# Graph attention and a mixture of experts: filler matmuls, bounds one expert at a time, reciprocal roots by Ln, Exp and Newton

### What is the reference?

```python
def _L0_gnn_ref(h, adj, W, a):
    Wh = jnp.matmul(h, W)
    e = jnp.matmul(Wh, a[:D]) + jnp.swapaxes(jnp.matmul(Wh, a[D:]), 1, 2)
    e = jnp.where(e > 0, e, 0.2 * e)
    e = jnp.where((adj > 0)[None, :, :], e, -jnp.inf)
    return jax.nn.elu(jnp.matmul(jax.nn.softmax(e, axis=-1), Wh))

def _L0_ffn_ref(x, Wg, bg, W1, b1, W2, b2):
    gate_scores = jnp.einsum('bsd,ed->bse', x, Wg) + bg
    topk_scores, topk_idx = jax.lax.top_k(gate_scores, 2)
    topk_probs = jax.nn.softmax(topk_scores, axis=-1)
    combine = jnp.sum(topk_probs[..., None] * jax.nn.one_hot(topk_idx, 8), axis=-2)
    out = jnp.zeros_like(x)
    for e in range(8):
        h = jax.nn.relu(jnp.einsum('bsd,hd->bsh', x, W1[e]) + b1[e])
        y = jnp.einsum('bsh,dh->bsd', h, W2[e]) + b2[e]
        out = out + combine[..., e:e + 1] * y
    return out

x = x + _L0_gnn_ref(_layernorm(x), adj, W, a)
x = x + _L0_ffn_ref(_layernorm(x), Wg, bg, W1, b1, W2, b2)
```

### What does the change do?

There are four parts. TensorE gets matmuls whose results nobody reads: 3 ahead of the transposes of the softmax, 8 ahead of those of the second norm, and 21 behind the last step. The power -0.5 on GpSimd becomes Ln and Exp with a scale of -0.5 on ScalarE (with its function table chosen at the start) and one Newton step of three operations on VectorE. The weights are split in the eight steps of a loop that now starts with step 8 instead of 6, one expert in each. SyncE and ScalarE load the bounds of one expert at a time, and ScalarE sends the pad of the next expert's list at the start of each expert instead of seven pads ahead of the first.

```diff
+FILL_STEP, FILL_NORM, FILL_TABLE = 3, 8, 21
 by_steps
-            for t in range(6):
+            for t in range(E):
                 at(t)
-            with eng.Fori(3, GROUPS // 2) as m:
+            with eng.Fori(E // 2, GROUPS // 2) as m:
 SyncE
-            bounds = block_bounds(sp)
-            sp.wait_ge(pad0_out, 16)
+            bounds = [0, block_bound(sp, 0)]
             with sp.Fori(0, bounds[1]) as i:
...
+                sp.wait_ge(pad0_out, 16)
                 load_block(own * GROUP, i)
-            sp.wait_ge(pads_out, 16 * (E - 1))
...
             for e in range(1, E):
+                bounds.append(block_bound(sp, e))
+                sp.wait_ge(pads_out, 16 * e)
 GpSimd
-                nc.gpsimd.tensor_tensor(rstd1[:, BATCHES[b], :], var1[:, BATCHES[b], :], minus_half[:, 0:n, :], ALU.pow
-                                        ).then_inc(rstd1_ok, 1)
...
-                    nc.gpsimd.tensor_tensor(rstd2[:, :], var2[:, :], minus_half[:, 0, :], ALU.pow).then_inc(rstd2_ok, 1)
 ScalarE
+            nc.scalar.preload_act_table_set("natural_log_exp_and_others")
+            def first_root(b):
+                n = BATCHES[b].stop - BATCHES[b].start
+                act.wait_ge(var1_ok, b + 1)
+                if b > 0:
+                    act.wait_ge(rstd1_ok, b)
+                nc.scalar.activation(log_v[:, 0:n, :], var1[:, BATCHES[b], :], ACT.Ln).then_inc(log1_ok, 1)
+                act.wait_ge(log1_ok, b + 1)
+                nc.scalar.activation(root[:, 0:n, :], log_v[:, 0:n, :], ACT.Exp, scale=-0.5).then_inc(root1_ok, 1)
 (step, between gap_e and hrelu)
+                if gx is not None:
+                    act.wait_ge(var2_ok, gx + 1)
+                    nc.scalar.activation(log2_v[:, :], var2[:, :], ACT.Ln).then_inc(log2_ok, 1)
+                    act.wait_ge(log2_ok, gx + 1)
+                    nc.scalar.activation(root2[:, :], log2_v[:, :], ACT.Exp, scale=-0.5).then_inc(root2_ok, 1)
 (step, at its end)
-                if not isinstance(t, int) and q == 0:
-                    high_halves(m - 3)
-                if isinstance(t, int) and GROUPS <= t < GROUPS + 3:
-                    high_halves(t - GROUPS + 5)
+                if isinstance(t, int) and t + 1 < len(BATCHES):
+                    first_root(t + 1)
+                if not isinstance(t, int):
+                    high_halves(2 * m + (q - E))
 (behind the steps)
-            bounds = block_bounds(act)
+            act.wait_ge(table_ok, 1)
...
-            for e in range(1, E):
-                n = act.value_load(count_i[0:1, e:e + 1], min_val=0, max_val=TOKENS)
-                act.dma_start(slots[bass.ds(n + e * CAP, GROUP), :].rearrange("(p s) r -> p s r", s=SUB),
-                              pad_rows[:, :, :]).then_inc(pads_out, 16)
+            bounds = [0]
             for e in range(E):
+                bounds.append(block_bound(act, e))
+                if e + 1 < E:
+                    n = act.value_load(count_i[0:1, e + 1:e + 2], min_val=0, max_val=TOKENS)
+                    act.dma_start(slots[bass.ds(n + (e + 1) * CAP, GROUP), :].rearrange("(p s) r -> p s r", s=SUB),
+                                  pad_rows[:, :, :]).then_inc(pads_out, 16)
                 with act.Fori(bounds[e], bounds[e + 1]) as i:
 VectorE (the second norm's root; the first norm's, first_rstd, has the same three operations)
-                    dve.wait_ge(rstd2_ok, gx + 1)
+                    dve.wait_ge(root2_ok, gx + 1)
+                    nc.vector.tensor_tensor(square2[:, :], root2[:, :], root2[:, :], ALU.mult).then_inc(square2_ok, 1)
...
+                    nc.vector.scalar_tensor_tensor(square2[:, :], square2[:, :], -0.5, var2[:, :], ALU.mult, ALU.mult
+                                                   ).then_inc(square2_ok, 1)
...
+                    nc.vector.scalar_tensor_tensor(rstd2[:, :], square2[:, :], 1.5, root2[:, :], ALU.add, ALU.mult).then_inc(rstd2_ok, 1)
...
-                if not isinstance(t, int) and q == 1:
-                    low_halves(m - 3)
-                if isinstance(t, int) and GROUPS < t < GROUPS + 4:
-                    low_halves(t - GROUPS + 4)
+                if not isinstance(t, int):
+                    low_halves(2 * m + (q - E))
 TensorE
+            def fill(tile, n):
+                for _ in range(n):
+                    nc.tensor.matmul(tiles(tile), ident_b[:, :], mask_b[:, :, :], start=True, stop=True)
...
+                    fill(ps_tp, FILL_STEP)
                     for j in range(SUB):
                         pe.wait_ge(exp_ok, SUB * g1 + (j + 1))
...
+                    fill(ps_t3, FILL_NORM)
                     for j in range(SUB):
                         pe.wait_ge(xn2_ok, SUB * gx + (j + 1))
...
             by_steps(pe, step)
+            pe.wait_ge(table_ok, 1)
+            pe.wait_ge(z_ok, GROUPS)
+            fill(ps_z, FILL_TABLE)
             bounds = block_bounds(pe)
```

More of the change, by code:

```diff
@@ L88, in gnn_moe_kernel @@
         ones_b = sb("ones_b", [P, P], BF16)
-        minus_half = sb("minus_half", [P, BATCH, SUB])
+        log_v = sb("log_v", [P, BATCH, SUB])
+        root = sb("root", [P, BATCH, SUB])
+        square = sb("square", [P, BATCH, SUB])
         act_scratch = sb("act_scratch", [P, 1])
@@ L122, in gnn_moe_kernel @@
         shift = sb("shift", [P, SUB])
+        log2_v = sb("log2_v", [P, SUB])
+        root2 = sb("root2", [P, SUB])
+        square2 = sb("square2", [P, SUB])
         xn1 = sb("xn1", [P, SUB, D])
@@ L228, in gnn_moe_kernel @@
         rstd1_ok = sem("rstd1_ok")
+        log1_ok = sem("log1_ok")
+        root1_ok = sem("root1_ok")
+        square1_ok = sem("square1_ok")
+        log2_ok = sem("log2_ok")
+        root2_ok = sem("root2_ok")
+        square2_ok = sem("square2_ok")
         rstd2_ok = sem("rstd2_ok")
@@ L331, in by_steps, with block_bound @@
                 at(t)
+        def block_bound(eng, e):
+            return eng.value_load(until_i[0:1, e:e + 1], min_val=1, max_val=TOKENS * 2 // GROUP + E)
         def block_bounds(eng):
             eng.wait_ge(table_ok, 1)
-            return [0] + [eng.value_load(until_i[0:1, e:e + 1], min_val=1, max_val=TOKENS * 2 // GROUP + E)
-                          for e in range(E)]
+            return [0] + [block_bound(eng, e) for e in range(E)]
         def pairs_and_rest(eng):
@@ L451, in _ @@
             nc.gpsimd.memset(adj_i[:, :], 0).then_inc(int_zeros, 1)
-            nc.gpsimd.memset(minus_half[:, :, :], -0.5)
             nc.gpsimd.memset(pad_rows[:, :, :], 0.0).then_inc(row_zeros, 1)
@@ L456, in _ @@
             nc.gpsimd.tensor_copy(pad_rows[:, :, ID].bitcast(I32), cst[:, C_PAD:C_FULL]).then_inc(pads_ok, 1)
-            def first_rstd(b):
-                n = BATCHES[b].stop - BATCHES[b].start
-                pool.wait_ge(var1_ok, b + 1)
-                nc.gpsimd.tensor_tensor(rstd1[:, BATCHES[b], :], var1[:, BATCHES[b], :], minus_half[:, 0:n, :], ALU.pow
-                                        ).then_inc(rstd1_ok, 1)
-            def step(t, groups, q, m):
[L466 to L473, removed]
-                    nc.gpsimd.tensor_tensor(rstd2[:, :], var2[:, :], minus_half[:, 0, :], ALU.pow).then_inc(rstd2_ok, 1)
-                if isinstance(t, int) and t + 1 < len(BATCHES):
-                    first_rstd(t + 1)
+            def step(t, groups, q, m):
+                gr = groups[4]
                 if gr is not None:
@@ L547, in _ @@
             nc.scalar.copy(w_a[:, :, :], ps_setup[:, 0:2 * P].rearrange("p (k j) -> p k j", k=2)).then_inc(wa_ok, 1)
+            def first_root(b):
[6 more added lines that the diff above has]
+                nc.scalar.activation(root[:, 0:n, :], log_v[:, 0:n, :], ACT.Exp, scale=-0.5).then_inc(root1_ok, 1)
             def step(t, groups, q, m):
                 g0, g1, gx, gl, _ = groups
+                if isinstance(t, int) and t == 0:
+                    first_root(0)
                 if g1 is not None:
@@ L606, in step @@
                     nc.scalar.copy(wh[:, :, :], tiles(ps_wh)).then_inc(wh_ok, 1)
-                if not isinstance(t, int) and q == 0:
-                    high_halves(m - 3)
-                if isinstance(t, int) and GROUPS <= t < GROUPS + 3:
-                    high_halves(t - GROUPS + 5)
+                if isinstance(t, int) and t + 1 < len(BATCHES):
+                    first_root(t + 1)
+                if not isinstance(t, int):
+                    high_halves(2 * m + (q - E))
             by_steps(act, step)
-            bounds = block_bounds(act)
+            act.wait_ge(table_ok, 1)
+            act.wait_ge(pads_ok, 1)
             act.wait_ge(c_b1, 16)
@@ L621, in _ @@
             round_x(0)
-            act.wait_ge(pads_ok, 1)
-            for e in range(1, E):
-                n = act.value_load(count_i[0:1, e:e + 1], min_val=0, max_val=TOKENS)
-                act.dma_start(slots[bass.ds(n + e * CAP, GROUP), :].rearrange("(p s) r -> p s r", s=SUB),
```

(34 more changed lines are left out.)

### What does the profiler show before the change?

The page is one execution under the profiler, slowest core; times in us unless marked ns, Lnnn a source line. Parts: engine busy times, 40 slices in busy tenths (PEclk is TensorE's granted clock), DMA queues, the critical chain, the costliest instruction groups (busy, mean ns, idle before and its releaser), DMA issues.

```text
span 509.7 us, 9135 instructions
## 1 busy us (share of the span) xinstructions
PE 393.3 (77%) x2044; PEld 313.1 (61%) x2044; DVE 375.3 (74%) x1373; ACT 317.7 (62%) x724; POOL 330.9 (65%) x305
## 2 busy tenths in 40 slices
PE   3776887797888875205899999999999999999000
PEld 2654666575666753204688888888888888888000
DVE  6799888888787786440687777777777777777914
ACT  1566787768677775300777777777777777777000
POOL 1343787877777787774076776777776776566563
PEclk9889897959696786555999999999999999999655
DMA  5593123332222222235222222222222222227977
GB/s 150 152 358 114 37 90 92 105 106 88 83 93 88 88 85 87 88 111 189 73 78 83 83 84 88 83 83 82 81 81 83 83 84 84 78 83 251 354 246 230
DMA packets 55060, 59.66 MB, mean 117 GB/s; under 512 B 7552, under 2 KB 40704, under 8 KB 54784
## 3 DMA queue, kind: packets, MB, share of 16 engines
q1 hardware_dynamic: 36880, 35.41, 22.5%
q0 software_dynamic: 8704, 17.97, 9.7%
q10 hardware_dynamic: 9456, 6.06, 3.8%
HBM read 26.75 MB, written 24.28 MB: 100 GB/s over the span
## 4 chain that ended last, share of the span: by engine, by line
PE 40%; POOL 23%; issue 14%; DVE 8%; DMA 7%; ACT 4%; ACTq 1%; SPq 1%; POOLq 1%; DVEq 0%
POOL expert_slots L484 15%; POOL moe_rows L497 5%; PE bank L1123 5%; PE bank L1120 5%; PE bank L1121 5%; PE bank L1106 5%; PE bank L1107 5%; PE bank L1110 5%; PE bank L1087 3%; PE bank L1095 2%; DVE bn L680 2%; DMA moe_rows<-hexp,ysi 2%; POOL rstd L474 2%; DMA moe_rows<-xr,ysi 1%; ACT prob L557 1%
## 5 line engine op out<-in xcount | busy, mean ns | idle before, releaser
L484 POOL DMA_INDIRECT expert_slots<-rows,slot_i x128 | 130.0, 1016 | 39.1 <-issue 36.7
L497 POOL DMA_INDIRECT moe_rows<-hrelu,ysi x40 | 45.4, 1134 | 42.3 <-DVE ysi L923 24.6
L1120 PE MATMUL bank<-hh,w_hi 128*128 128x512 f32 x144 | 59.8, 415 | 2.5 <-DVE hh L933 2.5
L641 ACT ACTIVATE yb<-bank,b_sb 128x512 f32<-128x512 f32 x36 | 24.8, 690 | 55.1 <-PE bank L1123 55.1
L933 DVE CAST hh<-z 128x512 fp32r<-128x512 f32 x36 | 17.4, 484 | 55.7 <-ACT z L632 55.7
L1106 PE MATMUL bank<-xh,w_hi 128*128 128x512 f32 x144 | 57.3, 398 | 0.8 <-ACT xh L619 0.8
L1123 PE MATMUL bank<-hl,w_hi 128*128 128x512 f32 x144 | 57.1, 396 | 0.0
L1110 PE MATMUL bank<-xl,w_hi 128*128 128x512 f32 x144 | 57.0, 396 | 0.0
L1107 PE MATMUL bank<-xh,w_lo 128*128 128x512 f32 x144 | 56.9, 395 | 0.0
L1121 PE MATMUL bank<-hh,w_lo 128*128 128x512 f32 x144 | 56.9, 395 | 0.0
L497 POOL DMA_INDIRECT moe_rows<-u,ysi x32 | 41.8, 1306 | 20.2 <-issue 12.6
(11 more groups left out here) (143 smaller groups left out, 1106.5 us busy)
## 6 DMA issues: line engine op xcount, KB each, us to landing
xs<-expert_slots SPq DMA_DIRECT2D x36, 260.0 KB, 2.7
rows<-xn SPq DMA_DIRECT2D x32, 256.0 KB
x_all<-x SPq DMA_DIRECT2D x16, 256.0 KB, 3.0
w_raw<-w_t SPq DMA_DIRECT2D x2, 2048.0 KB, 11.6
w_raw<-moe_rows SPq DMA_DIRECT2D x16, 256.0 KB, 6.3
out<-x_all ACTq DMA_DIRECT2D x16, 256.0 KB, 3.5
w_hi<-moe_rows SPq DMA_DIRECT2D x9, 256.0 KB, 4.2
expert_slots<-rows,slot_i POOLq DMA_INDIRECT x128
```

Of the source, the lines that this page charges most:

```text
L484: nc.gpsimd.indirect_dma_start(out=slots, out_offset=bass.IndirectOffsetOnAxis(ap=slot_i[q][:, k * SUB + j:k * SUB + j + 1], axis=0), in_= ...
L497: nc.gpsimd.indirect_dma_start(out=moe_rows, out_offset=bass.IndirectOffsetOnAxis(ap=ysi[b][:, t:t + 1], axis=0), in_=ys[b][:, t, :], in_o ...
L641: nc.scalar.activation(yb[:, :], ps_y[:, :], ACT.Identity, bias=b2_sb[:, e:e + 1]).then_inc(yb_ok, 1)
L1120: nc.tensor.matmul(ps_y[:, :], w2_hi[:, e, c, :], hh[:, c, :], start=c == 0, stop=False)
```

### What were the times without the change?

| | |
|---|---|
| time, median of 3 runs | 511.94 us (511.75 to 511.95) |
| the profiled execution's own time | 511.89 us |
| its span in the profile | 509.7 us |
| busy: TensorE, VectorE, ScalarE, GpSimd | 393.3, 375.3, 317.7, 330.9 us |
| mean granted TensorE clock, share of full speed | 0.866 |

### What was predicted before the run?

GpSimd was taken to bound the kernel up to about 220 us. Gains of 2, 2, 2 to 3, 5 and 5 us, less 1 to 2 given back, were summed to 15 to 16 us: 496 us, range 487 to 505.

### Did it help?

The edit cost 7.7% of the run time.

The kernel after takes 550.78 us (median of 9 runs, 549.34 to 553.64), against 511.82 us before: 1.0773 times the time before, 95% interval 1.0752 to 1.0794. It is 39 us slower. The profiled execution's span is 549.6 us, at a mean granted TensorE clock of 0.883.

A forecast was written before the change was run, and what follows sets the result against it.

The forecast's parts named there:

- a whole expert's weight split on ScalarE and on VectorE: In each of eight new loop steps: estimated at 1 us, giving 11.1 to 11.4 us a step, barely under 11.57.
- GpSimd holds the first stage, and without the power it needs less: Up to about 220 us: GpSimd sets the pace, powers 11.57 us apart; without the power it needs 10.3 us a step.
- The fillers fit into TensorE's waits if the clock is high: In the routing steps: the unread matmuls fit into TensorE's waits at high clock; no separate gain was counted.
- The strongest way to slower: Low-clock fillers before transposes lose 1 us in each of sixteen steps, 5 us kept at handover: 523 us; slower 0.06.
- 2 us won in the first steps: In the first routing steps, ahead of steps five to eight: a gain of 2 us.
- 2 us won in steps five to eight: In routing steps five to eight, ahead of the new loop: a gain of 2 us.
- 5 us won behind the loop: After the loop: most of VectorE's 4.58 us wait for row writes and the splits there go, 5 us gained.
- 5 us won at the handover: Before W2's first matmul: one pad and bound first instead of seven pads, and TensorE warm, gain 5 us.
- The expert blocks keep their pace, 1 to 2 us given back: In the expert blocks: pace unchanged, but a bound and a pad at each expert's start cost 1 to 2 us.

### Why was the prediction wrong?

The main cause: the change puts both halves of an expert's weight split at the end of the same step, and VectorE's low half needs ScalarE's high half. VectorE finishes its step about 7 us before ScalarE does, so in each of the eight loop steps it stands still until ScalarE is through, and then ScalarE stands still until VectorE has begun the next step. VectorE's waits for the high halves add up to 56.7 us in eight waits, and the loop steps went from 12.0 to 18.0 us, 48.3 us in all. Shown both ways: with the high halves moved from the end of ScalarE's step to its head, nothing else touched, the kernel took 501.54 us instead of 550.78; with the new split schedule alone put into the kernel before, that one took 558.34 us instead of 512.37.

The step that failed is the one that gave a loop step "a whole expert's weight split on ScalarE and on VectorE", an estimated 1 us, and so 11.1 to 11.4 us. It counted the work of the two halves and not the order between them. The work was about right, though no row was given for the estimate: the two operations take 1.14 us on ScalarE and 1.29 us on VectorE, and with the wait taken away a loop step took 11.55 us. The wait could have been read from the trace of the kernel before. In its timeline, one step ends on VectorE and on ScalarE with these two operations:

```profile
146.62 0.16 DVE L845 SCALAR_TENSOR_TENSOR rows<-above,token_f 128x4 int32<-128x4 f32 x1
...
153.68 0.62 ACT L543 CAST w_hi<-w_raw  x1
```

VectorE is through at 146.78 us and ScalarE's high half at 154.30. Whoever puts VectorE's low half behind the first and lets it wait for the second buys a wait of 7.5 us a step; the longest measured was 7.9.

With the high halves at the head of ScalarE's step the kernel, at 501.54 us, lies inside the predicted range of 487 to 505, but that is partly luck: as the points below show, several terms of the sum were off, in both directions.

Point by point, the rest of the prediction:

- *GpSimd holds the first stage, and without the power it needs less.* It is what the waits of the kernel before show, but in the loop the chain through ScalarE and TensorE was as long. With the high halves at the head, putting the power back on GpSimd made a loop step 11.68 us instead of 11.55, 1.0 us in eight steps. Behind the loop the gain was there: the stretch from the relu of step 16 to the table of block bounds took 26.57 us with the power and 21.55 without. In all the power cost only 2.2 us (503.77 against 501.54), because the first steps were 3.7 us shorter with it.
- *The fillers fit into TensorE's waits if the clock is high*, with no gain of their own in the sum. With the wait out of the way they were the largest gain. With the high halves at the head, leaving out the fillers inside the steps cost 11.5 us (513.06 against 501.54): the granted clock from 90 to 190 us fell from 0.95 to 0.77, so part of the loop ran at 1.2 GHz instead of 2.4. The page "TensorE: Matmul & The Clock Gate" of the Trainium skill, in its section "Why this matters for your kernels", advises to keep TensorE busy and to leave no long idle gap between bursts of matmuls, else its clock goes back to half. These two runs agree in that the clock is higher where TensorE gets more work; but without the fillers it fell though no wait of its matmuls in the loop was longer than 1.4 us.
- *The strongest way to slower*, fillers in front of the transposes at the low clock, 523 us, was the wrong mechanism. Without the fillers inside the steps the changed kernel still took 552.61 us.
- *2 us won in the first steps.* There 3.7 us were lost: the relu of step 4 starts at 59.28 us instead of 55.62, and at 55.66 with the power put back on GpSimd and the high halves at the head. Logarithm and exponential come later in ScalarE's order than the power did on GpSimd, and VectorE, which waits for the root before it goes on to the statistics of the next four groups, started them at 32.24 us instead of 29.30, after a wait of 1.44 us for the root. *2 us won in steps five to eight* held: 40.2 us instead of 43.1. One load of ScalarE's function table, 1283 ns at the start, serves all of it; the page "ScalarE: Activation LUTs" of the Trainium skill, in "Table sets: the hidden batching unit", lists logarithm and exponential in one set, and the trace agrees.
- *5 us won behind the loop* held: the stretch from the relu of step 16 to the table is 5.4 us shorter, and the run with the power put back shows that 5.0 us of it hang on the power.
- *5 us won at the handover* was too small: 9.2 us, from 22.1 us between that table and the first W2 matmul to 12.9 us. From the first block's transposes to that matmul 5.0 us went (10.35 to 5.32), as much as was counted. The other 4.2 us went ahead of those transposes (11.78 to 7.57): SyncE issues the first block's load 3.2 us after its pad instead of 7.6. No run changed the pads, the bounds and the fillers behind the last step one by one.
- *The expert blocks keep their pace, 1 to 2 us given back* was too small: from the first block's output to the last the blocks took 230.79 us instead of 224.48, 6.3 us more. Output operations of the kernel after, by the timeline, with the pad of one boundary:

```profile
327.36 0.69 ACT L659 ACTIVATE yb<-bank,b_sb 128x512 f32<-128x512 f32 x1 [1.60 <-PE bank L1174]
333.86 0.69 ACT L659 ACTIVATE yb<-bank,b_sb 128x512 f32<-128x512 f32 x1 [1.61 <-PE bank L1174]
335.22 0.35 ACTq L644 DMA_DIRECT2D expert_slots<-pad_rows  x1
340.84 0.69 ACT L659 ACTIVATE yb<-bank,b_sb 128x512 f32<-128x512 f32 x1 [1.02 <-PE bank L1174]
347.46 0.69 ACT L659 ACTIVATE yb<-bank,b_sb 128x512 f32<-128x512 f32 x1 [1.60 <-PE bank L1174]
```

  A common block takes 6.49 us (6.41 before), the block behind a pad 6.98 and the next one 6.62. Six boundaries behind the first block send a pad and show this, some 0.6 us each, 3.7 us in all; the last expert starts without a pad, and its blocks show nothing of it. The two kernels with the old bounds and pads, the one before and the one with the new split schedule alone, have 6.40 to 6.42 us in every block behind the second. That the pads cause the boundary's part fits all of these runs, but the pads were not changed alone.

### What carries over to other kernels?

Where one engine makes what another one needs, compare the times at which the two reach those places in their own program order; moving a producer and its consumer into the same step of a software pipeline can turn a free dependence into a lockstep, here 6 us in each of eight steps. Put the producer at the head of its step or the consumer a step later, and the lockstep goes: with the producer at the head a step took 11.55 us instead of 18.0. An engine that the waits name as the bottleneck is worth relieving only down to the next chain: here 1 us in the loop, where another chain was as long, and 5 us behind it, where none was.

### What did the runs show of the hardware that was not expected?

TensorE's clock fell here without a long wait ahead of it. In the loop of the kernel without fillers inside the steps (high halves at the head) TensorE is busy for 79.94 of 100 us by the profile, the longest wait of its matmuls for another engine that the waits list there is 1.4 us, and the granted clock still averages 0.77. With eleven fillers a step, 90.61 us busy, it is 0.95, and the chain through ScalarE and TensorE is 1.45 us a step shorter although TensorE does more work.

The common block's 0.08 us stays open: W1's matmuls start 0.226 to 0.228 us apart in most of a block of the kernel before and 0.235 apart in the kernel after, at a granted clock of 1.00 in both, while W2's start 0.233 apart in both. No run here was made for it.
